# An adaLN transformer block with routed experts: score banks handed over singly, and a new order of the step

### What is the reference?

```python
mod = (silu(c) @ wmod).reshape(16, 6, 1, -1)          # shifts, scales, gates
h = layernorm(x) * (1 + ca) + sa
q = h @ w_dq.T @ w_uq.T
k, v = split(h @ w_dkv.T @ w_ukv.T, 2)
attn = softmax(q k^T * SCALE + causal mask)           # per head, 256 x 256
x = x + ga * ((attn @ v) @ w_out.T)
h = layernorm(x) * (1 + cb) + sb
top = argmax(softmax(h @ Wg.T))                       # 0 or 1 per token
x = x + gb * (expert 0 or expert 1 of h)              # gelu / relu, two layers
```

### Which lines change?

Scores and maxima are handed over by one PSUM bank (512 columns) at a time: `s_done` and `max_done` now count banks, and each `row_max` is two reductions. The lists of all engines' steps are reordered, so that the score chunks stand further apart, and some pieces move to a later lag (chunks 4 and 5 of `st_chunk`, `values` 2 and 3, `gate_attn`, `add_attn`, `rank`, `place`, `put_rows`); LAGS goes from 5 to 6. The bank table changes with it. The rows that fill the gap are written after batch 13 rather than after batch 14, eight transfers instead of six, from a used slot of `xs`. In the expert tiles VectorE runs `gate` after the hidden layer and the next tile's low part, no longer between them.

```diff
-        FILLS = (TS + S) // P
+        FILL_BATCH = NB - 3
+        FILLS = (TS + (NB - 1 - FILL_BATCH) * S) // P
-        BANK = dict(T1=ps_c, Q=ps_b, CKV=ps_o, K=ps_c, V=ps_b, MT=ps_a, OT0=ps_a, OT1=ps_c, AT=ps_a, OP=ps_a, RANK=ps_c,
-                    PVa=ps_o, PVb=ps_b)
-        LAGS = 5
+        BANK = dict(CKV=ps_a, K=ps_a, OT1=ps_a, AT=ps_a, T1=ps_b, Q=ps_b, V=ps_b, MT=ps_c, RANK=ps_c, OT0=ps_c, OP=ps_c,
+                    PVa=ps_o, PVb=ps_o)
+        LAGS = 6
@@ SyncE, step
-                load_maxima(at(3))
                 rest_of_weights(at(0))
                 stack_q(at(1), 0)
+                load_maxima(at(3))
...
-                load_last_gate(at(4))
+                load_last_gate(at(5))
@@ TensorE, s_chunk
-                wait(pe, max_done, CH * b.n + c)
-                for n, h in enumerate(heads):
-                    pe.matmul(ps_s[:, n * width:(n + 1) * width], ...)
                 for bank in range(2):
-                    mm = masked(ps_s[:, bank * 512:(bank + 1) * 512], a_bank, width - P, future_b)
-                mm.then_inc(s_done, 1)
+                    wait(pe, max_done, 2 * (CH * b.n + c - 1) + bank + 1)
+                    for n in range(bank * a_bank, (bank + 1) * a_bank):
+                        h = heads[n]
+                        pe.matmul(ps_s[:, n * width:(n + 1) * width], ...)
+                    masked(ps_s[:, bank * 512:(bank + 1) * 512], a_bank, width - P, future_b).then_inc(s_done, 1)
@@ TensorE, the step after
+                s_chunk(at(2), 0)
+                st_chunk(at(4), 4)
+                compress(at(1), ("AT", at(5)), ("K", at(2)))
+                project_q(at(1), ("T1", at(1)))
+                s_chunk(at(2), 1)
+                turn_maxima(at(3), ("OP", at(5)), ("MT", at(4)))
+                st_chunk(at(4), 5)
+                values(at(4), 2, ("PVa", at(4)))
+                expand_k(at(1), ("CKV", at(1)))
+                rank(at(6), ("MT", at(3)), ("OP", at(5)), ("RANK", at(7)))
+                s_chunk(at(2), 2)
+                values(at(4), 3)
+                st_chunk(at(3), 0)
+                expand_v(at(1), ("Q", at(1)))
+                s_chunk(at(2), 3)
+                turn_values(at(4), 1, ("K", at(1)), ("AT", at(5)))
+                turn_values(at(4), 0, ("RANK", at(6)), ("MT", at(3)), ("OP", at(5)))
+                st_chunk(at(3), 1)
+                turn_z1(at(0), ("V", at(1)))
+                s_chunk(at(2), 4)
+                turn_attn(at(4), ("OT1", at(4)))
+                st_chunk(at(3), 2)
+                values(at(3), 0, ("PVb", at(4)))
+                s_chunk(at(2), 5)
+                st_chunk(at(3), 3)
+                values(at(3), 1)
+                project_out(at(4), ("OT0", at(4)))
@@ ScalarE, the step after
+                exponentials(at(4), 4)
+                ckv_hi(at(1))
+                q_first(at(1))
+                maxima_rows(at(3))
+                exponentials(at(4), 5)
+                q_second(at(1))
+                k_first(at(1))
                 values_copy(at(4), 1)
                 exponentials(at(3), 0)
+                v_copy(at(1))
+                k_second(at(1))
+                exponentials(at(3), 1)
+                modulate(at(0))
                 attn_hi(at(4))
                 exponentials(at(3), 2)
                 h_high(at(0))
                 exponentials(at(3), 3)
                 values_copy(at(3), 0)
@@ VectorE, row_max
-                dve.wait_ge(s_done, CH * b.n + c + 1)
-                dve.tensor_reduce(dst, ps_s[:].rearrange("p (h k) -> p h k", h=n), AX_X, ALU.max).then_inc(max_done, 1)
+                tile, first, n = (0, 8 * c, 4) if c < 2 else (1, 4 * c - 8, 2)
+                for bank in range(2):
+                    h0 = first + bank * n
+                    dve.wait_ge(s_done, 2 * (CH * b.n + c) + bank + 1)
+                    dve.tensor_reduce(mx[:, tile, h0:h0 + n], ps_s[:, 512 * bank:512 * (bank + 1)].rearrange(...),
+                                      AX_X, ALU.max).then_inc(max_done, 1)
@@ VectorE, the step after
                 row_max(at(2), 0)
+                gate_attn(at(5))
+                later_stats(at(0))
                 ckv_low(at(1))
+                row_max(at(2), 1)
+                q_rest(at(1))
+                later_normalise(at(0))
+                row_max(at(2), 2)
+                place(at(6))
+                k_rest(at(1))
+                second_stats(at(5))
+                row_max(at(2), 3)
                 divide(at(4), 1)
                 divide(at(4), 0)
+                row_max(at(2), 4)
                 attn_low(at(4))
                 modulate_2(at(5))
                 row_max(at(2), 5)
                 split_maxima(at(2))
+                choose_expert(at(5))
@@ VectorE, an expert tile
                 hidden(i, 0)
-                gate(i - 1, 0)
                 hidden(i, 1)
                 hidden_low(i, 0)
-                gate(i - 1, 1)
...
                 up_weights(i + 1)
+                tile_low(i + 1)
+                gate(i - 1, 0)
+                gate(i - 1, 1)
                 target_rows(i)
-                tile_low(i + 1)
@@ GpSimd, put_rows, fill_gap and the step
-                if b.n == NB - 1:
+                if b.n == FILL_BATCH + 1:
                     pool.wait_ge(filled, 16 * FILLS)
...
-                if b.off or b.n != NB - 2:
+                if b.off or b.n != FILL_BATCH:
...
-                                            comb[b.pair][:, m % TT, :], None).then_inc(filled, 16)
+                                            used_x, None).then_inc(filled, 16)
...
+                add_attn(at(5))
                 later_inverse(at(0))
                 q_third(at(1))
+                put_rows(at(6))
+                inverse_deviation(at(5), 1)
                 k_third(at(1))
+                number_rows(at(5))
                 h_low(at(0))
-                fill_gap(at(5))
+                fill_gap(at(6))
```

More of the change, by code:

```diff
@@ L455, in s_chunk @@
                 a_bank = 512 // width
-                for n, h in enumerate(heads):
-                    pe.matmul(ps_s[:, n * width:(n + 1) * width], qs[b.third][0:R, h, tile * P:(tile + 1) * P],
-                              ks[b.third][0:R, h, 0:width], start=n % a_bank == 0, stop=False)
                 for bank in range(2):
-                    mm = masked(ps_s[:, bank * 512:(bank + 1) * 512], a_bank, width - P, future_b)
-                mm.then_inc(s_done, 1)
+                    wait(pe, max_done, 2 * (CH * b.n + c - 1) + bank + 1)
+                    for n in range(bank * a_bank, (bank + 1) * a_bank):
+                        h = heads[n]
+                        pe.matmul(ps_s[:, n * width:(n + 1) * width], qs[b.third][0:R, h, tile * P:(tile + 1) * P],
+                                  ks[b.third][0:R, h, 0:width], start=n % a_bank == 0, stop=False)
+                    masked(ps_s[:, bank * 512:(bank + 1) * 512], a_bank, width - P, future_b).then_inc(s_done, 1)
             def st_chunk(b, c):
@@ L644, in step @@
                 s_chunk(at(2), 0)
[L645 to L649, removed]
-                s_chunk(at(2), 1)
-                expand_k(at(1), ("OT1", at(4)), ("T1", at(1)))
+                st_chunk(at(4), 4)
+                compress(at(1), ("AT", at(5)), ("K", at(2)))
+                project_q(at(1), ("T1", at(1)))
+                s_chunk(at(2), 1)
+                turn_maxima(at(3), ("OP", at(5)), ("MT", at(4)))
[5 more added lines that the diff above has]
+                values(at(4), 3)
                 st_chunk(at(3), 0)
-                turn_attn(at(4), ("OT0", at(4)))
-                s_chunk(at(2), 2)
-                st_chunk(at(3), 1)
                 expand_v(at(1), ("Q", at(1)))
                 s_chunk(at(2), 3)
+                turn_values(at(4), 1, ("K", at(1)), ("AT", at(5)))
[4 more added lines that the diff above has]
+                turn_attn(at(4), ("OT1", at(4)))
                 st_chunk(at(3), 2)
-                turn_z1(at(0), ("K", at(1)))
-                project_out(at(4), ("AT", at(4)))
-                s_chunk(at(2), 4)
+                values(at(3), 0, ("PVb", at(4)))
+                s_chunk(at(2), 5)
                 st_chunk(at(3), 3)
[L663 to L666, removed]
                 values(at(3), 1)
-                st_chunk(at(3), 5)
-                values(at(3), 2, ("V", at(1)), ("PVb", at(4)))
-                values(at(3), 3)
+                project_out(at(4), ("OT0", at(4)))
             mt_out = BANK["MT"][0:3 * NH, 0:P].bitcast(BF16)
@@ L857, in step @@
             def step(at):
+                exponentials(at(4), 4)
[5 more added lines that the diff above has]
+                k_first(at(1))
                 values_copy(at(4), 1)
[L859 to L862, removed]
                 exponentials(at(3), 0)
-                q_second(at(1))
+                v_copy(at(1))
+                k_second(at(1))
+                exponentials(at(3), 1)
+                modulate(at(0))
```

(43 more changed lines are left out.)

### Where does the old version spend its time?

One profiled execution on the slowest core, in us unless ns is written; L12 is line 12 of the kernel. 1 busy time (PEld: TensorE's weight loads), 2 busy tenths in 40 slices (PEclk: granted clock), 3 DMA queues, 4 the chain that ended last, 5 costly groups with the idle time before them and its releaser, 6 DMA issues.

```text
span 636.2 us, 11540 instructions
## 1 busy us (share of the span) xinstructions
PE 480.8 (76%) x4137; PEld 379.0 (60%) x4137; DVE 435.1 (68%) x892; ACT 294.5 (46%) x425; POOL 218.3 (34%) x239
## 2 busy tenths in 40 slices
PE   4644898888788887879878887977720799999981
PEld 3332676766566566666656665745420688888871
DVE  4656555869669596695866968756352388788882
ACT  1342455535545355453444544533410475667650
POOL 8312103233333242332423324122243035445555
PEclk9956798997989879998799898999955699999996
DMA  9579379569486594874938849552335944450111
GB/s 271 146 84 116 58 110 137 78 134 150 108 161 91 130 149 106 154 102 127 145 102 155 106 115 153 90 118 93 92 97 196 376 143 141 143 196 4 42 42 49
DMA packets 58216, 79.65 MB, mean 125 GB/s; under 512 B 6943, under 2 KB 47008, under 8 KB 58160
## 3 DMA queue, kind: packets, MB, share of 16 engines
q1 hardware_dynamic: 53392, 59.76, 50.0%
q0 software_dynamic: 4768, 19.16, 7.8%
HBM read 34.12 MB, written 19.75 MB: 85 GB/s over the span
## 4 chain that ended last, share of the span: by engine, by line
PE 32%; DVE 23%; issue 23%; POOL 12%; ACT 5%; DMA 3%; SPq 1%; POOLq 0%; DVEq 0%; ACTq 0%
DVE mx L1105 9%; POOL out L1465 5%; PE ps_s L457 5%; PE ps_t L479 4%; ACT p_all L855 4%; POOL tile_rows L1458 4%; PE ps_t L439 3%; PE ps_s L439 3%; DVE z L976 2%; DVE z L1004 2%; POOL ln_rs L1343 2%; PE ps_b L496 2%; DVE ln_st L949 2%; PE ps_o L496 1%; DVE ln_mv L953 1%
## 5 line engine op out<-in xcount | busy, mean ns | idle before, releaser
L1105 DVE TENSOR_REDUCE mx<-ps_s 128x4 f32<-128x1024 f32 (+1 forms) x96 | 117.1, 1219 | 80.9 <-PE ps_s L439 80.7
L855 ACT ACTIVATE p_all<-ps_t 128x1024 f32<-128x1024 f32 x96 | 98.3, 1024 | 121.6 <-PE ps_t L439 121.0
L457 PE MATMUL ps_s<-ks,qs 96*128 96x256 bf16 (+1 forms) x512 | 63.9, 261 | 57.3 <-DVE mx L1105 48.6
L1343 POOL TENSOR_TENSOR ln_rs<-ln_ve,neg_half 128x2 f32<-128x2 f32 x32 | 23.0, 718 | 210.9 <-DVE ln_ve L955 210.8
L457 PEld LDWEIGHTS ps_s<-ks,qs 96*128 96x128 bf16 x512 | 37.7, 102 | 72.6 <-DVE mx L1105 53.3
L479 PE MATMUL ps_t<-qs,ks 99*128 99x256 bf16 (+1 forms) x512 | 63.5, 259 | 10.5 <-ACT p_all L855 4.8
L479 PEld LDWEIGHTS ps_t<-qs,ks 99*128 99x128 bf16 x512 | 39.6, 101 | 26.0 <-ACT p_all L855 11.6
L406 PE MATMUL ps_s<-down_w,hid_hi 128*128 128x256 f32 x144 | 42.6, 296 | 9.6 <-DVE hid_lo L1267 9.3
L439 PE MATMUL ps_s<-future_b,ident_b 128*128 128x256 bf16 (+1 forms) x192 | 47.1, 329 | 0.0
L439 PE MATMUL ps_t<-past_b,ident_b 128*128 128x256 bf16 (+1 forms) x192 | 46.6, 326 | 0.0
L1465 POOL DMA_INDIRECT out<-tile_rows,row_of x36 | 38.7, 1075 | 21.0 <-POOL tile_rows L1458 12.8
(11 more groups left out here) (210 smaller groups left out, 1281.1 us busy)
## 6 DMA issues: line engine op xcount, KB each, us to landing
qs<-parts_q SPq DMA_DIRECT2D x96, 128.0 KB, 3.8
ks<-parts_k SPq DMA_DIRECT2D x96, 128.0 KB, 5.8
tile_rows<-sorted_scratch SPq DMA_DIRECT2D x9, 1026.0 KB, 9.9
rows<-mod_rows_scratch SPq DMA_DIRECT2D x16, 384.0 KB
tile_rows<-sorted_scratch SPq DMA_DIRECT2D x9, 512.0 KB, 8.1
xs<-x SPq DMA_DIRECT2D x16, 256.0 KB
comb<-mod_rows_scratch SPq DMA_DIRECT2D x32, 128.0 KB
p_all<-wmod SPq DMA_DIRECT2D x1, 1024.0 KB, 6.5
```

What stands on the lines that cost most here:

```text
L457: pe.matmul(ps_s[:, n * width:(n + 1) * width], qs[b.third][0:R, h, tile * P:(tile + 1) * P], ks[b.third][0:R, h, 0:width], start=n % a_ba ...
L855: act.activation((p0, p1)[tile][:, h0:h0 + n, :], ps_t[:].rearrange("p (h s) -> p h s", h=n), ACT.Exp, scale=SCALE).then_inc(exp_done, 1)
L1105: dve.tensor_reduce(dst, ps_s[:].rearrange("p (h k) -> p h k", h=n), AX_X, ALU.max).then_inc(max_done, 1)
```

### How long did it take before?

| what | value |
|---|---|
| median of 3 runs | 639.72 us |
| the profiled execution's own time | 637.98 us |
| its span in the profile | 636.2 us |
| TensorE (PE) busy | 480.8 us, 76% |
| VectorE (DVE) busy | 435.1 us, 68% |
| ScalarE (ACT) busy | 294.5 us, 46% |
| GpSimd (POOL) busy | 218.3 us, 34% |

### Faster or slower?

Faster: a run takes 2.1% less time than it did.

The changed kernel takes 627.08 us (median of 8 runs, 625.07 to 628.09), the kernel before 639.56 us beside it. The ratio is 0.9794 (95% interval 0.9776 to 0.9812): 2.1% faster. The profiled execution spans 625.7 us, where that of before spans 636.2.

The account below looks back on a forecast made before the run. It took the steady pipeline's step of 25.0 us to be bound by TensorE and VectorE waiting for each other by turns, no engine filling it. The sum: about 639.7 - 27 - 7 + 3 - 1 = 608 us, range 590 to 630.

Parts of the forecast that it names:

- The step that failed: Steady pipeline: 1.8 of TensorE's 3.5 us of waits a step go; step of 23.2 us, times 15 gives -27 us.
- Twelve reductions: VectorE's steady step: splitting six reductions adds an estimated 0.9 us, with more hand-overs about 20 us, close to TensorE's 20.8.
- The drain: End of the pipeline: eight fills a batch earlier hide behind the last batch's work, -7 us; sixth lag's added step, +3 us.
- The expert tiles: Expert tiles: moving the gates may save a little in each tile and cost some at the end, 0 to -3 us.
- The strongest way to the other side: Steady pipeline: VectorE becomes the limit, one fresh wait a step; 1 us longer gives about 648 us; slower overall given 0.08.

### Why was the prediction right in direction and put the time 19 us too low?

It said 608 us (590 to 630), faster by 31 us; the kernel took 627.1, faster by 12.5. The time lies inside the range, and the gain is 40% of what was forecast.

**What was right.** TensorE and VectorE waited for each other by turns, and the change was to end that. On TensorE's side it did, more fully than forecast: of 336 us in the steady pipeline TensorE waited 35.5 us for maxima and 12.1 us for exponentials, and afterwards 0.2 us for both. VectorE's wait for scores stayed as it was (65.3 and 66.0 us); with half of every stacking transfer left out it was 6.4 of 240 us.

**The step that failed** is "of TensorE's 3.5 us of waits I expect 1.8 to go: a step of 23.2 us". All 3.5 us went, but 3.2 us came back as a new wait, for a transfer, for which the sum had no term; so the step fell from 25.04 to 24.28 us only. This is the main cause of the measured outcome: the first transposed scores of a step now wait for the transfer that brings the maxima (44.1 of 336 us, where it was 1.2). In the changed order SyncE issues that transfer behind three transfers that stack the parts of q, that is, copy them into the rows from which the scores are made. Those wait for the last transposed scores that read the buffer they write, and the change moved just these scores into the next step: in the steady stretch SyncE waited for them 12 times (69.0 us), in the kernel before not once. In one step the maxima were ready at 241.6 us, issued at 244.25 and used at 248.4. I read the engines' waits in the trace before, and not the place of each transfer in its queue, although the diff moved that line and the row with the busy times gave the DMA engines a share of 0.67.

**What the runs showed in its place.** With the maxima's transfer put back to the front alone, the kernel took 617.0 us: some 10 us of the missing gain. In the execution profiled, the fastest at 611.3 us, the old wait was down to 0.5 us, and 34.4 us stood instead as a wait for the stacked parts ahead of a step's first scores, behind DMA engines that were full. With half of every stacking transfer left out besides, the kernel took 568.6 us and the step 20.8 us. So the engines alone would allow a step below the 23.2 us forecast, and the passage of the transfers held it above: 23.4 us with the maxima first, 23.3 us with the shift that follows. The two together were not tried. The cleanest evidence leaves the work as it is: with all pipeline buffers moved on by 32 bytes, which makes the transfers' packets take 74 ns instead of 83, the changed kernel took 610.5 us where it had taken 627.1 (2.5% less by the ratios to the kernel before), and the kernel before the same way 634.1 us (0.7% less). The new order took TensorE from waits for engines to waits for transfers.

**The clock.** In the step looked at, TensorE's idle 3.5 us were followed by about 6 us at a granted clock of 0.50. With half of every stacking transfer left out the clock of the steady stretch was 0.99, and TensorE's work a step took 230.94 / 240 x 20.84 = 20.1 us instead of 290.39 / 336 x 24.28 = 21.0. That it was the stops that held the clock down is argued from these rows and was not tried apart. The sum had taken the busy time as fixed, at 279.60 / 336 x 25.04 = 20.8 us; the changed kernel's was 0.1 us more, at a mean clock of 0.91 where it had been 0.92, so the clock explains little of the miss.

**Smaller terms.** Twelve reductions cost VectorE 124.1 us against 117.1, 0.44 us a step where I estimated 0.9: a pair takes 1.28 us, since the second starts before the first has ended. VectorE came to 256.92 / 336 x 24.28 = 18.6 us a step, not to 20. The hand-over by single banks and the new order are substitutes: the one alone gave 1.1%, the other without it 1.8%, both together 2.1%.

**The drain** was to gain 7 us from the fills and lose 3 to the sixth lag; it gained 1.2. The eight fills are a batch earlier, but they still stand before the last add on GpSimd, which started 4.2 us after its operand was ready (457.5 to 461.7 us), and the rows of the batch before wait for the fills to land, which puts the last deviation 5.4 us after its variance (464.25 to 469.68). Filling another batch earlier freed that end, and the drain was still 49.0 us long.

**The expert tiles** were to gain 0 to 3 us and lost 1.3. TensorE and VectorE do gain: from the first transposition to the last low part it is 119.5 us instead of 125.2. But gates at the end of a tile reach GpSimd late, and it starts its last write 13.7 us after VectorE's last gate, where it was 7.2. With the gates of the last but one tile alone put back, this part was shorter by 1.8 us by one profile of each, and the kernel took 625.1 us, which the intervals do not separate from 627.1. GpSimd is then occupied through the last three tiles.

**The strongest way to the other side** was VectorE as the limit, with one new wait in each step: about 648 us (its terms, 639.7 + 16 - 7, make 648.7). The new wait came, 3 us of it, but it was TensorE's, and the waits that went were a little larger.

### What carries over to other kernels?

When a reordering takes away the waits between engines, look at the transfers next: for each one that the new order moves, ask when its data is ready, what stands ahead of it in the issuing engine's list and what that waits for. A transfer that no engine waited for before can hold the step afterwards, and its pace then counts: one wait removed uncovers the next. When a run gains far more than its reason allows, look for what else it moved; here it was the address of every buffer behind a table that had grown by 8 bytes.

### What did the runs show of the hardware?

- **Where buffers begin in SBUF changed the pace of the transfers between them.** With rows of 1,024 bytes that begin 224 bytes past a multiple of 256 a packet took 83 ns in the changed kernel and 0.619 x 16 x 240 us / 23089 = 103 ns in the kernel before; begun at a multiple of 256 it took 74 and 90 ns. No instruction differed, and the kernels were 2.5% and 0.7% faster. The address is not all: at the lower one a packet took 96 ns (0.622 x 16 x 240 us / 24800) with the maxima issued first. The Trainium skill, "DMA: Bandwidth & Descriptors", section "How a descriptor splits into AXI transactions", says that a descriptor that does not start at a multiple of 256 bytes fetches from the boundary below and pays for bytes that it does not use; by its rule a row here would cost 39 beats instead of 32, an estimate of 1.22 times as much. By that rule the trace agrees in direction, with 1.13 and 1.14 times; the packets counted include those of other transfers.
- **TensorE's clock after a short stop.** In the changed kernel an idle stretch of 3.5 us, inside a step that is otherwise busy, was followed by about 6 us at 0.50.
- **In the expert tiles a subtraction on VectorE is slow beside an add of GpSimd.** The same subtraction (`hid_lo`, 128x512) takes 0.68 us at the median and up to 2.4 us. In the changed kernel the six beside which a whole such add ran took 2.15 to 2.39 us, and those with no add beside them about 0.7 us. In the kernel with the gates of the last but one tile put back one took 2.13 us from 596.52, while an add ran from 596.80 to 598.09. That the add is the cause was not tried.
